# A Mamba stage with SiLU from ScalarE's table, and a top-16 attention whose sums come from products

### What is the reference?

```python
def mamba(x, ...):                       # on layer_norm(x)
    xm, res = jnp.split(x @ in_proj_w, 2, axis=-1)
    xc = silu(sum(conv_w[:, k] * xp[:, k:k + L, :] for k in range(4)) + conv_b)
    B, C = jnp.split(xc @ x_proj_w, 2, axis=-1)
    delta = jax.nn.softplus(xc @ dt_proj_w + dt_proj_b)
    A = -jnp.exp(A_log)
    y = selective_scan(xc, delta, A, B, C, Dp)   # h = h*exp(d*A) + d*B*u; y = sum(h*C) + u*Dp
    y = y * silu(res)
    return y @ out_proj_w

# top-16 attention, 8 heads of 16 channels
logits = jnp.einsum('bmd,bpd->bmp', qd * scale, kd)
_, idx = lax.top_k(logits, 16)
attn = jax.nn.softmax(jnp.einsum('bmd,bmkd->bmk', q * scale, k_sel), axis=-1)
out = jnp.einsum('bmk,bmkd->bmd', attn, v_sel)
return out @ wo_w.T + wo_b
```

### What does the change do?

In the Mamba stage ScalarE loads another table once per image, computes both SiLUs from it, and loads the old table again. TensorE adds `D * u` to the sum over the states with a diagonal matrix. VectorE multiplies that sum by `silu(res)`, where GpSimd had done it. ScalarE makes three of the roundings and copies that split the B and C rows. Several steps have new places in the order. In the top-16 stage the values and a matrix of ones have separate products, so that values and sums arrive in matching places; the copy on ScalarE and the product with `sel` are gone, and VectorE, not GpSimd, multiplies by the reciprocal.

```diff
 # Mamba, setup
+                for h in range(HALF):
+                    nc.vector.tensor_scalar(diag[:, h, :], c.ident[:, :], c.col("D", h), None, ALU.mult)
 # Mamba, GpSimd
-                    yield 25
+                    yield 13
...
-                    yield 25.6
+                    yield 13.6
...
-                    yield 10
-                    pool.wait_ge(r["yd"], m + 1)
-                    pool.wait_ge(r["out"], m)
-                    nc.gpsimd.tensor_tensor(yg[:, :, :], yd[:, :, :], sres[:, s], ALU.mult).then_inc(r["yg"], 1)
+                    yield 0
 # Mamba, TensorE
-                    yield 17.55
+                    yield 13.5
                     pe.wait_ge(r["u"], m + 1)
...
                     if k == 0:
-                        pe.wait_ge(r["yd"], m)
+                        pe.wait_ge(r["yg"], m)
                         pe.wait_ge(r["mo"], m)
+                        for h in range(HALF):
+                            nc.tensor.matmul(py[:, h, :], diag[:, h, :], u_[:, s, h, :], start=(h == 0), stop=False)
                     for n_ in range(n0, n0 + n):
                         last = nc.tensor.matmul(py[:, 0:HALF, :], c.ident[:, :], dA[:, :, n_, 1:LT],
-                                                start=(n_ == 0), stop=(n_ == S - 1))
+                                                start=False, stop=(n_ == S - 1))
 # Mamba, ScalarE
-                    yield 10.2
-                    act.wait_ge(r["e1"], m + 1)
-                    nc.scalar.activation(eu[:, :, :, :], eu[:, :, :, :], ACT.Exp, scale=-1.0).then_inc(r["e"], 1)
-                    yield 10.3
-                    act.wait_ge(r["e"], m + 1)
-                    nc.scalar.activation(eu[:, :, :, :], eu[:, :, :, :], ACT.Ln, bias=c.eps[:, 3:4]).then_inc(r["lne"], 1)
-                    yield 10.4
-                    act.wait_ge(r["lne"], m + 1)
-                    nc.scalar.activation(eu[:, :, :, :], eu[:, :, :, :], ACT.Exp, scale=-1.0).then_inc(r["rec"], 1)
-                    yield 24.1
+                    yield 8.5
+                    nc.scalar.preload_act_table_set(SILU_SET)
+                    act.wait_ge(r["proj"], m + 1)
+                    old(act, r["yg"], m - 1)
+                    for h in range(HALF):
+                        last = nc.scalar.activation(u_[:, s, h, :], pa[:, h, 0:NT], ACT.Silu, bias=c.col("conv_b", h))
+                    last.then_inc(r["u"], 1)
+                    act.wait_ge(r["res"], m + 1)
+                    nc.scalar.activation(sres[:, s], pr[:, :, 0:NT], ACT.Silu).then_inc(r["sres"], 1)
+                    nc.scalar.preload_act_table_set(LN_SETS)
+                    yield 14.0
+                    act.wait_ge(r["bc"], m + 1)
+                    old(act, pbs["rows"], (m - 1) * 2 * NG)
+                    nc.scalar.activation(bc3[:, s, :], pr[0:PARTS * 2 * S, 0, 0:NT], ACT.Copy).then_inc(r["hi"], 1)
+                    yield 14.1
...
-                    yield 24.3
+                    yield 14.3
...
-                    yield 24.4
+                    yield 14.4
...
+                    yield 17
+                    act.wait_ge(r["rest"], m + 1)
+                    nc.scalar.activation(r2[:, :], r1[:, :], ACT.Copy).then_inc(r["mid"], 1)
+                    act.wait_ge(r["mid"], m + 1)
+                    nc.scalar.activation(bc3[2 * S:4 * S, s, :], r2[2 * S:4 * S, :], ACT.Copy).then_inc(r["spread"], 1)
 # Mamba, VectorE (the SiLU arithmetic at 10.1, 17.5 and 17.6 is gone)
+                    yield 16
+                    dve.wait_ge(r["hi"], m + 1)
+                    dve.wait_ge(r["parts"], m)
                     q = 2 * S
-                    nc.vector.tensor_copy(bc3[:, s, :], pr[0:PARTS * q, 0, 0:NT]).then_inc(r["hi"], 1)
-                    yield 26.4
-                    dve.wait_ge(r["hi"], m + 1)
                     nc.vector.tensor_tensor(r1[:, :], pr[0:PARTS * q, 0, 0:NT], bc3[:, s, :], ALU.subtract).then_inc(r["rest"], 1)
-                    yield 25.84
-                    dve.wait_ge(r["rest"], m + 1)
-                    nc.vector.tensor_copy(r2[:, :], r1[:, :]).then_inc(r["mid"], 1)
-                    yield 24.6
-                    dve.wait_ge(r["mid"], m + 1)
-                    nc.vector.tensor_copy(bc3[q:2 * q, s, :], r2[q:2 * q, :])
+                    yield 19.5
+                    dve.wait_ge(r["spread"], m + 1)
                     nc.vector.tensor_tensor(bc3[2 * q:, s, :], r1[2 * q:, :], r2[2 * q:, :], ALU.subtract).then_inc(r["parts"], 1)
...
-                    for h in range(HALF):
-                        last = nc.vector.scalar_tensor_tensor(yd[:, h, :], u_[:, s, h, :], c.col("D", h), py[:, h, :], ALU.mult, ALU.add)
-                    last.then_inc(r["yd"], 1)
+                    dve.wait_ge(r["out"], m)
+                    nc.vector.tensor_tensor(yg[:, :, :], py[:, 0:HALF, :], sres[:, s], ALU.mult).then_inc(r["yg"], 1)
 # top-16, GpSimd
-                    yield 8.3
-                    pool.wait_ge(r["rz"], m + 1)
-                    pool.wait_ge(r["xc"], m)
-                    nc.gpsimd.tensor_tensor(at[:, :, :], au[:, :, :], rz[:, :, :], ALU.mult).then_inc(r["at"], 1)
 # top-16, TensorE
-                    pe.wait_ge(r["lnz"], m)
-                    for x in range(2):
-                        for keys, v, n in ((lo, vlo, P), (hi, vhi, KHI)):
-                            for j in range(4):
-                                h = 2 * j + x
-                                last = nc.tensor.matmul(po[32 * j:32 * j + 32, x, 0:NT], v[0:n, s, 32 * h:32 * h + 32],
-                                                        keys[0:n, s, h * NT:(h + 1) * NT], start=(n == P), stop=(n == KHI))
+                    pe.wait_ge(r["at"], m)
+                    for z in range(2):
+                        for x in range(2):
+                            for keys, v, n in ((lo, vlo, P), (hi, vhi, KHI)):
+                                for j in range(4):
+                                    h = 2 * j + x
+                                    w = ones[0:n, x, :] if z else v[0:n, s, x * P + 32 * j:x * P + 32 * j + 32]
+                                    last = nc.tensor.matmul(po[32 * j:32 * j + 32, z, 0:NT], w, keys[0:n, s, h * NT:(h + 1) * NT],
+                                                            start=(x == 0 and n == P), stop=(x == 1 and n == KHI))
                     last.then_inc(r["pv"], 1)
-                    yield 7.2
-                    pe.wait_ge(r["au"], m + 1)
-                    nc.tensor.matmul(po[:, :, 0:NT], sel[:, :], au[:, :, :], start=True, stop=True).then_inc(r["zs"], 1)
...
-                    for x in range(2):
-                        nc.tensor.matmul(fa[:, 0:NT], wox[:, x, :], at[:, x, :], start=(x == 0), stop=False)
+                    nc.tensor.matmul(fa[:, 0:NT], wo[:, :], at[:, :], start=True, stop=False)
 # top-16, ScalarE
-                    nc.scalar.activation(au[:, :, :], po[:, :, 0:NT], ACT.Copy).then_inc(r["au"], 1)
-                    yield 7.6
-                    act.wait_ge(r["zs"], m + 1)
-                    nc.scalar.activation(rz[:, :, :], po[:, :, 0:NT], ACT.Ln).then_inc(r["lnz"], 1)
+                    nc.scalar.activation(rz[:, :], po[:, 1, 0:NT], ACT.Ln).then_inc(r["lnz"], 1)
                     act.wait_ge(r["lnz"], m + 1)
-                    nc.scalar.activation(rz[:, :, :], rz[:, :, :], ACT.Exp, scale=-1.0).then_inc(r["rz"], 1)
+                    nc.scalar.activation(rz[:, :], rz[:, :], ACT.Exp, scale=-1.0).then_inc(r["rz"], 1)
 # top-16, VectorE, finish
-                    yield 0
+                    yield 8.9
+                    dve.wait_ge(r["rz"], m + 1)
+                    dve.wait_ge(r["xc"], m)
+                    nc.vector.tensor_tensor(at[:, :], po[:, 0, 0:NT], rz[:, :], ALU.mult).then_inc(r["at"], 1)
```

More of the change, by code:

```diff
@@ L310, in mamba_stage @@
     LT = NT + 1
-    names = ["h_shift", "h", "mean", "xc", "sq", "var", "lnv", "rstd", "xn", "xnp", "proj", "res", "e", "e1", "lne", "rec",
+    names = ["h_shift", "h", "mean", "xc", "sq", "var", "lnv", "rstd", "xn", "xnp", "proj", "res",
              "u", "sres", "dt", "bc", "absz", "expz", "softp", "relu_z", "delta", "du", "hi", "rest", "mid",
-             "parts", "out", "mo", "yd", "yg", "ysum_most", "ysum", "chdone"]
+             "spread", "parts", "out", "mo", "yg", "ysum_most", "ysum", "chdone"]
     LATE = 4
+    SILU_SET = "silu_and_others"
     r = Round(nc, "mam", names, 1, dma=["mo_out"])
@@ L339, in mamba_stage @@
         xnp = sb("xnp", [P, TAPS - 1 + NT])
-        eu = sb("eu", [P, 2, HALF, NT])
+        diag = sb("diag", [P, HALF, P])
         u_ = sb("u_", [P, SLOTS, HALF, NT])
@@ L347, in mamba_stage @@
         r2 = sb("r2", [PARTS * 2 * S, NT], BF16)
-        yd = sb("yd", [P, HALF, NT])
         yg = sb("yg", [P, HALF, NT])
@@ L505, in scan, with total @@
                             rows(k + BANKS, S)
-                        total(m, k)
+                        total(m, s, k)
                     yield 28
```

(60 more changed lines are left out.)

### What did one profiled run look like?

How to read it: one execution, slowest core, us unless ns; L and a number is a source line. 1 busy time by engine, 2 the same in 40 slices (tenths; PEclk the granted TensorE clock), 3 DMA queues, 4 the chain that set the end, 5 groups by cost and what they waited for, 6 DMA issues and landing times. The chain is left out here.

```text
span 12310.8 us, 221019 instructions
## 1 busy us (share of the span) xinstructions
PE 8929.6 (73%) x62287; PEld 6653.3 (54%) x62287; DVE 7588.9 (62%) x19547; ACT 5773.2 (47%) x14503; POOL 5359.0 (44%) x6317
## 2 busy tenths in 40 slices
PE   6566666666666678888887888888878888853673
PEld 3455555555555456666665555555545555752442
DVE  9788888888888834444445777777733333348513
ACT  1455455455445455555565555555533333432421
POOL 3444444444444412222225888888811111110373
PEclk9788888888888889999999999999956666875686
DMA  2000000000000000000000000000000000100133
GB/s 82 6 3 3 3 3 3 3 3 3 3 3 3 3 13 10 10 10 10 10 10 4 0 0 0 0 0 0 0 1 0 0 0 0 44 36 0 31 55 97
DMA packets 122609, 142.67 MB, mean 12 GB/s; under 512 B 17063, under 2 KB 107687, under 8 KB 122407
## 3 DMA queue, kind: packets, MB, share of 16 engines
q1 hardware_dynamic: 89687, 106.23, 2.8%
q0 software_dynamic: 30976, 24.53, 1.4%
q10 hardware_dynamic: 1872, 11.08, 0.2%
HBM read 84.42 MB, written 57.36 MB: 12 GB/s over the span
## 5 line engine op out<-in xcount | busy, mean ns | idle before, releaser
L671 DVE TENSOR_TENSOR_SCAN mam_dB<-mam_dA,mam_dB 128x1360 f32<-128x1360 f32 x512 | 1623.1, 3190 | 29.6 <-DVE mam_dB L660 29.2
L520 PE MATMUL mam_py<-mam_dA,ident 128*128 128x338 f32 x4096 | 1265.1, 453 | 0.0
L590 ACT ACTIVATE mam_dA<-mam_delta,mam_A 128x338 f32<-128x338 f32 x2048 | 1010.4, 569 | 539.6 <-PE mam_py L520 538.3
L437 POOL TENSOR_TENSOR mam_dA<-mam_dB,mam_brow 128x1014 f32<-128x1014 f32 x256 | 552.6, 2159 | 1341.8 <-DVE mam_dB L671 1306.5
L520 PEld LDWEIGHTS mam_py<-mam_dA,ident 128*128 128x128 f32 x4096 | 736.2, 190 | 322.7 <-issue 28.6
L476 PE MATMUL mam_pa<-mam_u_,mam_wdt 128*128 128x169 f32 x1024 | 335.5, 508 | 701.0 <-DVE mam_u_ L628 701.0
L583 ACT ACTIVATE mam_brow<-mam_pb 128x507 f32<-128x507 f32 x512 | 298.9, 584 | 1084.7 <-PE mam_pb L491 1084.7
L1731 ACT ACTIVATE top_ex<-top_psc,top_nm 128x169 f32<-128x169 f32 (+1 forms) x1408 | 494.7, 398 | 664.5 <-POOL top_nm L1606 664.4
L1808 DVE MAX8 top_m<-top_psc 128x8 f32<-128x169 f32 (+1 forms) x1408 | 413.0, 331 | 622.2 <-POOL top_ex L1620 604.7
L1613 POOL TENSOR_SCALAR top_left<-top_left 128x338 f32<-128x338 f32 (+1 forms) x768 | 763.8, 995 | 61.5 <-DVE top_left L1820 1.4
L1647 PE MATMUL top_psc<-top_kk,top_qb 128*128 128x169 f32 (+1 forms) x2816 | 596.0, 332 | 153.0 <-ACT top_ex L1731 151.6
(11 more groups left out here) (487 smaller groups left out, 24674.4 us busy)
## 6 DMA issues: line engine op xcount, KB each, us to landing
tok_xo<-in_xoff SPq DMA_DIRECT2D x64, 196.0 KB, 2.4
moe_table<-gt_rows SPq DMA_DIRECT2D x13, 936.0 KB, 3.7
tok_xb<-in_xbase SPq DMA_DIRECT2D x64, 169.0 KB, 2.3
mamba_out<-mam_mo SPq DMA_DIRECT2D x128, 84.5 KB, 1.8
att_ma<-mamba_out SPq DMA_DIRECT2D x128, 84.5 KB, 1.9
att_mb<-mamba_out SPq DMA_DIRECT2D x128, 84.5 KB, 1.9
moe_acc<-gt_accs SPq DMA_DIRECT2D x13, 832.0 KB, 3.7
ln_x<-moe_acc SPq DMA_DIRECT2D x13, 832.0 KB, 6.4
```

What stands on the lines that cost most here:

```text
L437: nc.gpsimd.tensor_tensor(dA[:, :, n0:n0 + n, 1:LT], dB[:, :, n0:n0 + n, 1:LT], across(brow[:, u, 0:n, :], 1, HALF), ALU.mult).then_inc(ai ...
L520: last = nc.tensor.matmul(py[:, 0:HALF, :], c.ident[:, :], dA[:, :, n_, 1:LT], start=(n_ == 0), stop=(n_ == S - 1))
L590: nc.scalar.activation(dA[:, :, n, 1:LT], delta[:, s], ACT.Exp, scale=A[:, n:n + 1]).then_inc(das["da"], 1)
L671: last = nc.vector.tensor_tensor_scan(flat(dB), flat(dA), flat(dB), 0.0, ALU.mult, ALU.add)
```

### What were the times without the change?

| | us |
|---|---|
| median of three runs | 12321.45 |
| the profiled execution | 12312.6 |
| its span | 12310.8 |
| Mamba, one image (from the timeline) | 30.3 |
| Mamba, VectorE busy in 2000 to 3000 us | 851 |
| Mamba, TensorE busy in 2000 to 3000 us | 669 |
| one block of SiLU arithmetic on VectorE (L620 with L622, or L628 with L631) | 1.15 |
| VectorE's roundings and copies L636, L642, L645 | 0.33, 0.45, 0.20 |
| Mamba, the scans that nothing on GpSimd overlaps, each | 2.93 to 2.97 |
| top-16, one image (1000 us hold 54) | 18.4 |
| top-16, GpSimd busy in 7000 to 8000 us | 897 |
| top-16, TensorE and VectorE busy in 7000 to 8000 us | 812 and 714 |

### What was expected?

VectorE was taken to pace Mamba's scans, TensorE the stretch between them, and GpSimd (90% busy) the top-16 stage. Savings of 218 us in Mamba and 80 us in top-16, about 300 us, gave 12,020 us, range 11,870 to 12,210.

### What happened to the run time?

The edit hardly moved the run time (-0.31%).

The kernel took 12284.09 us (median of seven runs, 12280.53 to 12287.65) against 12321.62 us of the kernel before (seven runs on the same chips): a ratio of 0.9969, interval 0.9958 to 0.9981. The forecast was 12,020 us. The small gain is the difference of two larger terms of opposite sign, one from each stage.

What follows compares the result with a forecast made beforehand.

Steps and rivals of the forecast that it cites:

- Between the scans the D products add about 0.6 us: Mamba, between scans: D products lengthen TensorE's chain by about 0.6 us per image; simpler gating saves 0.2.
- 0.75 us comes back in the first scan: Mamba, scan beside GpSimd's gating: it took 3.81 us against about 2.95 for others; 0.75 us counted back once gating leaves.
- The two blocks of SiLU arithmetic leave the scans: Mamba, inside the scans: two blocks of SiLU arithmetic, 1.15 us each, leave VectorE.
- A wait of 0.6 us for ScalarE's rounding: Mamba, inside the scans: VectorE waits about 0.6 us for ScalarE's exponentials, table load, SiLU, then weight products and rounding.
- VectorE would only wait longer for TensorE: Mamba, between scans: rounding and copies leaving VectorE, about 1.0 us, only lengthen its wait for TensorE.
- a stall of VectorE takes 0.7 of these 1.3 us back: Top-16, VectorE's product before the fourth group's maxima: some 5 us stall, about 0.7 reaching GpSimd; 0.6 us gained per image.

### Why the forecast of 12,020 us missed

Measured was 12,284 us: 37.5 us less than before, where 300 were forecast. The direction was right; the Mamba stage went the other way.

**The main cause: TensorE's clock in the Mamba stage.** Moving SiLU to ScalarE's table made the products with `u` come earlier. They had stood 0.97 us ahead of the sums over the states; they ran at a granted clock of 0.50 (1.2 GHz) while nobody waited, and the sums behind them at 1.00 (2.4 GHz). After the change 6 to 8 us of idling lie there. The broadcast of the B and C rows and the products that add `D * u` (the D products) run at 0.50, and so do most of the first six sums: 1.40 us for D where 0.78 do at the full clock, 2.6 to 3.6 us for six sums where 1.9 do. This stands on the path, because the next image's mean and exponentials wait for those sums. With unused products filling the idle stretch, and nothing else edited, the kernel took 12,089 us: 195 us less, 1.50 us per image. That is net of a delay that the unused products themselves cause: in 65 of 118 images they last too long and hold the broadcast rows up by 0.9 to 1.1 us. With too few of them, 3.5 us stayed idle in half of the images and 1.5 us in the other half; in both the clock fell before or during this work, six sums took 2.6 to 3.6 us, and 12,250 us came out. The kernel before shows the same price in 4 of 116 images, where its sums ran at 0.50: the way to the next image's first scan took 17.8 us instead of 16.2.

The Trainium skill, "TensorE: Matmul & The Clock Gate", in "What's actually happening", says that the default state is throttled and activity releases it. These traces agree: 1.00 after the filled stretch, 0.50 after the idle one.

Point by point:

- *Between the scans the D products add about 0.6 us and the rest stays, net 0.4 more.* This is the step that failed. The way from the last scan to the next first one went from 16.2 to 18.6 us on average, 2.4 more. That TensorE sets this way was right: with the D products alone moved into the idle stretch the kernel took 12,140 us, 144 less. The size took every matmul at the speed it had before, and so missed that the change moves TensorE's idle time to just ahead of its critical work. From the first broadcast row to the end of the sixth sum TensorE took 2.2 us before and 4.8 after. With the clock held it took 2.7, so the 0.6 us for the D products was about right for the full clock, and the term left out was the clock.
- *0.75 us comes back in the first scan, since GpSimd's gating (the product of the scans' result with `silu(res)`) leaves.* Wrong. Four scans went from 4 x 3.189 to 4 x 3.309 us, 0.48 more instead of 0.75 less, by the trace alone. The gating had started inside the scan and waited for it (3.5 us instead of 0.9); what lengthened the first scan was a product on GpSimd that was already running. It still is, and the first scan went from 3.84 to 4.06 us. In addition GpSimd's sum for `delta` and product for `du` now start around the last scan, and where the sum starts first that scan takes 3.39 us instead of 2.97. The Trainium skill, "SBUF — State Buffer", in "SBUF: two separate sides", describes an exclusive lock between the two engines: whoever starts first keeps the port for the whole instruction, where VectorE's has two SBUF inputs and GpSimd's reads SBUF. The trace agrees: the scan and VectorE's last subtraction for the B and C rows (0.33 to 1.57 us) stretch beside GpSimd, while VectorE's products with one PSUM input stay at 1.21 us.
- *The two blocks of SiLU arithmetic leave the scans, 2.3 us.* Right: they are gone from VectorE, which is busy 757 of 1000 us instead of 851.
- *A wait of 0.6 us for ScalarE's rounding.* It did not come: VectorE's subtraction had 0.0 us of idling before it. The table load was 1.28 us as taken. The table loads were not the trouble.
- *VectorE would only wait longer for TensorE once the roundings leave.* Right: its wait ahead of the mean went from 1.1 to 3.7 us on average. VectorE's last subtraction for the B and C rows behaves alike: moving it away from GpSimd's products cut it from 1.17 to 0.33 us and the kernel by 2 us.
- *Top-16: a product of 0.92 us and a wait of 0.38 leave GpSimd, and a stall of VectorE takes 0.7 of these 1.3 us back.* GpSimd is the bound, as forecast, but the stall took nothing back: the gain was 1.26 us per image. VectorE did stall (5 us forecast, 3.1 measured on average), and GpSimd shows no wait for it, so VectorE had enough lead. With the Mamba stage left as before, the kernel took 12,142 us, 177 less.

The miss in Mamba is 2.8 us per image (1.7 less forecast, 1.09 more measured). Between the scans of two images it is 2.0: 2.4 more where 0.4 was forecast. The run with the clock held gave back 1.4 there and 1.50 in all. From the first scan's start to the fourth's end it is 0.8: 1.3 less (14.5 to 13.2) where 2.1 was forecast. There the scans are 1.2 us longer than forecast by the trace, and the wait that did not come takes 0.6 off. What remains, 0.6 between the scans and 0.2 inside, is not split further; the delay by the unused products, 0.5 us per image on average, covers at most that much of the 0.6. That a later `delta` and `du` would free the last scan was not tried.

### What carries over to other kernels?

Before moving work off or ahead on TensorE, look at the granted clock in the stretch before its critical products: work that costs nothing where it stands may be what brings the clock up, and when it moves, the products behind it can cost up to twice as much (1.9 us became 2.6 to 3.6 here). When two engines stretch each other, ask which of them started first; removing the one that waited gives nothing back to the other. A stall on an engine that is ahead of the bound can be free, as 3.1 us per image were here, so subtract the lead before charging it.

### What did the runs show of the hardware?

- After 3.54 us of idling behind 4.6 us of products at the full clock, TensorE began again at 0.50. After 1.51 us of idling behind the same products it began at 1.00, but the clock fell within the next products (0.78 over 1.08 us, then 0.54 over 3.17 us). After 1.0 us or less behind 7.1 us of products it stayed at 1.00 in every image.
- Equal idling did not always give an equal clock: in the kernel before, after about 1 us of idling behind 3.7 us of products, TensorE went on at 1.00 in 112 images and at 0.50 in 4.
- The clock rises in an idle stretch too: the kernel before shows 0.50 during 3.73 us of products and a mean of 0.81 in the 0.97 us of idling behind them, and 1.00 from then on.
- A VectorE operation of 0.33 us on 32 partitions took 1.57 us beside a GpSimd product that had started 0.8 us earlier.
- Two loads of an activation table per image, 1.28 us each, left no wait in VectorE's subtraction behind them (0.0 us). No run leaves them out, so their price is not shown.
